# A recommendation tower on one core: a rounding pass, a preparation and the top layers take other places in the step

**Profile.** How to read it: one execution, slowest core, us unless ns; L and a number is a source line. 1 busy time by engine, 2 the same in 40 slices (tenths; PEclk the granted TensorE clock), 3 DMA queues, 4 the chain that set the end, 5 groups by cost and what they waited for, 6 DMA issues and landing times.

```text
span 491.3 us, 6906 instructions
## 1 busy us (share of the span) xinstructions
PE 427.2 (87%) x2406; PEld 277.3 (56%) x2436; DVE 320.4 (65%) x522; ACT 227.9 (46%) x437; POOL 320.5 (65%) x324
## 2 busy tenths in 40 slices
PE   4278877999899989999899999999899999999997
PEld 1044444666466646666466655666456656666696
DVE  3367877577877764577787774677787784477500
ACT  1225555445544544445544545445554445444422
POOL 6777777777777777777777777777777777200000
PEclk9669999999999999999999999999999999999999
DMA  4222212100000000000000000000000000000000
GB/s 141 59 60 61 56 50 56 9 7 7 7 7 8 8 6 7 7 9 6 7 6 8 6 9 6 8 6 8 7 8 7 7 7 7 3 1 1 1 1 0
DMA packets 17644, 8.40 MB, mean 17 GB/s; under 512 B 6565, under 2 KB 16938, under 8 KB 17610
## 3 DMA queue, kind: packets, MB, share of 16 engines
q0 software_dynamic: 10240, 2.58, 6.7%
q1 hardware_dynamic: 7370, 5.39, 3.8%
HBM read 7.94 MB, written 0.00 MB: 16 GB/s over the span
## 4 chain that ended last, share of the span: by engine, by line
PE 48%; POOL 26%; issue 12%; DVE 8%; ACT 4%; DMA 1%; ACTq 0%; POOLq 0%; DVEq 0%
POOL emb L300 26%; PE l_ps L382 11%; PE x_ps L336 8%; PE prod_ps L366 6%; PE z_ps L314 4%; DVE low L663 3%; PE l_ps L403 3%; DVE x L638 3%; PE x_ps L331 2%; PE l_ps L408 2%; PE x_ps L343 2%; ACT high L524 2%; PE l_ps L399 2%; PE x_ps L332 1%; PE x_ps L333 1%
## 5 line engine op out<-in xcount | busy, mean ns | idle before, releaser
L300 POOL DMA_INDIRECT emb<-in_tables,rows_at x320 | 320.3, 1001 | 99.9 <-issue 97.2
L648 DVE TENSOR_TENSOR products<-z_ps,first 128x512 f32<-128x512 f32 x224 | 149.8, 681 | 8.7 <-ACT first L510 7.5
L663 DVE TENSOR_TENSOR low<-products,high 128x512 fp32r<-128x512 f32 x128 | 88.6, 692 | 93.3 <-ACT high L524 93.0
L382 PEld LDWEIGHTS l_ps<-prod,w_sb 128*128 128x128 f32 x624 | 74.8, 192 | 15.1 <-issue 15.1
L524 ACT CAST high<-products 128x512 fp32r<-128x512 f32 x128 | 79.6, 622 | 3.0 <-DVE products L648 2.2
L382 PE MATMUL l_ps<-prod,w_sb 128*128 128x128 f32 x624 | 79.1, 278 | 0.0
L314 PE MATMUL z_ps<-x,select 64*128 64x512 bf16 (+1 forms) x219 | 48.6, 392 | 30.8 <-DVE x L638 25.0
L336 PE MATMUL x_ps<-products,ws_a 128*128 128x512 f32 x128 | 70.8, 637 | 0.4 <-issue 0.2
L545 ACT COPY prod<-prod_ps 128x640 f32<-128x640 f32 x64 | 44.3, 693 | 41.5 <-PE prod_ps L366 41.5
L331 PE MATMUL x_ps<-high,ws_h 128*128 128x512 f32 x128 | 62.6, 489 | 0.6
L366 PE MATMUL prod_ps<-xb,x1t 64*128 64x160 f32 x512 | 52.1, 322 | 2.5 <-ACT x1t L536 2.5
(11 more groups left out here) (56 smaller groups left out, 357.7 us busy)
## 6 DMA issues: line engine op xcount, KB each, us to landing
emb<-in_tables,rows_at POOLq DMA_INDIRECT x320, 2.4
w_sb<-in_w SPq DMA_DIRECT2D x3, 640.0 KB, 4.5
weights<-in_wt SPq DMA_DIRECT2D x2, 512.0 KB, 3.8
w_sb<-in_w SPq DMA_DIRECT2D x1, 576.0 KB, 4.6
select_f<-in_select SPq DMA_DIRECT2D x1, 512.0 KB, 3.5
ws_a<-in_w0a SPq DMA_DIRECT2D x1, 448.0 KB, 4.7
ws_b<-in_w0b SPq DMA_DIRECT2D x1, 448.0 KB, 5.8
idx<-in_ids SPq DMA_DIRECT2D x1, 140.0 KB, 5.7
```

The source lines that it names most:

```text
L300: pool.indirect_dma_start(emb[0:rows, s % EMBS, j, :], None, tables, bass.IndirectOffsetOnAxis(ap=rows_at[0:rows, s, j:j + 1].bitcast(U32) ...
L382: last = nc.tensor.matmul(l2_ps[:, 0:GB], w1_sb[:, m, :], prod[:, g % 2, m, :], start=m == 0, stop=m == NF - 1)
L648: nc.vector.tensor_tensor(products[:, n % RING, :].rearrange("p (b d) -> p b d", d=D), z_bank(c)[:, :].rearrange("p (d b) -> p b d", d=D), ...
L663: nc.vector.tensor_tensor(low[:, i % len(SPLIT), :], products[:, n % RING, :], high[:, i % len(SPLIT), :], ALU.subtract).then_inc(split_lo ...
```

**Timings so far.**

| | us |
|---|---|
| median of 3 runs (lowest, highest) | 493.07 (492.35, 493.99) |
| profiled execution, its own time | 493.11 |
| its span in the trace | 491.3 |
| PE busy | 427.2 (87%) |
| DVE busy | 320.4 (65%) |
| POOL busy | 320.5 (65%) |
| ACT busy | 227.9 (46%) |

**Task.**

```python
e = jnp.stack([tbl_0[ids[:, 0]], ..., tbl_38[ids[:, 38]]], axis=1)     # (1024, 39, 16)
Xi = e; res = []
for W in [W0, W1]:                                                      # (39*39, 128), (39*128, 128)
    z = jnp.einsum('bmd,bnd->bdmn', e, Xi)
    Xi = jnp.einsum('bdp,po->bod', z.reshape(B, D, -1), W)
    res.append(Xi)
z = jnp.sum(jnp.concatenate(res, axis=1), axis=-1)                      # (1024, 256)
h = jnp.concatenate([z, dense_ctx], axis=1)
h = jnp.maximum(h @ W_top1 + b_top1, 0.0)                               # 272 -> 512
h = jnp.maximum(h @ W_top2 + b_top2, 0.0)                               # 512 -> 256
y = h @ W_top3                                                          # 256 -> 1
```

**Modification.** ACT rounds chunk 0 of the next step ahead of its copy of `x1`. DVE's preparation of the next step's entries, one block behind chunk 5 before, now stands in three places: `part_rest` ahead of the low part of chunk 4, `part_low` and `turn_parts` ahead of the products of chunk 6. ACT's `part_high` and `part_mid` stand ahead of the end of fill place 4. The seven blocks of the first two units' top layers are put into two steps each: four blocks in step 12 (places 0, 1, 3, 5) and three in step 16 (places 0, 1, 3); likewise 20 and 24. The third unit keeps its seven blocks in step 28.

```diff
-TOPS = [((0, 1), 12), ((2, 3), 20), ((4, 5), 28), ((6,), None), ((7,), None)]
+TOPS = [((0, 1), {12: 4, 16: 3}), ((2, 3), {20: 4, 24: 3}), ((4, 5), {28: 7}), ((6,), {}), ((7,), {})]
+TOP_FILLS = {4: (0, 1, 3, 5), 3: (0, 1, 3), 7: range(7)}
...
-        def top_layers_in(s):
-
-            return next((u for u, (_, at) in enumerate(TOPS) if at == s), None)
+        def top_block(s, i):
+
+            for u, (_, steps) in enumerate(TOPS):
+                if s in steps and i in TOP_FILLS[steps[s]]:
+                    begin = sum(n for at, n in steps.items() if at < s)
+                    return u, begin + list(TOP_FILLS[steps[s]]).index(i)
+            return None
+
+        def top_blocks_to(s):
+
+            return sum(n for _, steps in TOPS for at, n in steps.items() if at <= s)
...
-                    if g in (2, 4, 6):
-                        pe.wait_ge(mlp_copied, MLP * (g // 2))
+                    if top_blocks_to(GROUP * (g + 1)):
+                        pe.wait_ge(mlp_copied, top_blocks_to(GROUP * (g + 1)))
...
-                if top_layers_in(s) is not None:
-                    top_layers(top_layers_in(s), i)
+                if top_block(s, i):
+                    pe.wait_ge(outs_ready, s // GROUP - 1)
+                    top_layers(*top_block(s, i))
...
             copy_first(0)
+            round_high(0, 0)
             for s in range(STEPS):
-                round_high(s, 0)
                 end_fill(s, 0)
...
                 round_high(s, 4)
-                end_fill(s, 4)
-                round_high(s, 5)
                 if s + 1 < STEPS:
                     part_high(s + 1)
                     part_mid(s + 1)
+                end_fill(s, 4)
                 end_fill(s, 5)
-                round_high(s, 6)
                 end_fill(s, 6)
                 if s + 1 < STEPS:
                     copy_first(s + 1)
+                    round_high(s + 1, 0)
                 copy_x1(s)
...
-            def prepare(s):
-                part_rest(s)
-                part_low(s)
-                turn_parts(s)
-
-            prepare(0)
+            part_rest(0)
+            part_low(0)
+            turn_parts(0)
             for s in range(STEPS):
                 for c in range(CHUNKS):
+                    if c == CHUNKS - 1 and s + 1 < STEPS:
+                        part_low(s + 1)
+                        turn_parts(s + 1)
                     multiply_fields(s, c)
+                    if c == CHUNKS - 2 and s + 1 < STEPS:
+                        part_rest(s + 1)
                     if c:
                         take_low(s, c - 1)
-                    if c == 5 and s + 1 < STEPS:
-                        prepare(s + 1)
-                take_low(s, CHUNKS - 1)
                 spread_x(s)
```

More of the change, by code:

```diff
@@ L570, in end_fill @@
             def end_fill(s, i):
-                if top_layers_in(s) is not None:
-                    end_top(top_layers_in(s), i)
+                if top_block(s, i):
+                    end_top(*top_block(s, i))
                 if i == len(L2_FIELDS) - 1 and layer2_in(s) is not None and s % GROUP == GROUP - 1:
```

**Outcome.** New time over old: 0.9851, so faster.

The changed kernel takes 485.74 us (median of 4 runs, 483.9 to 487.59) against 493.26 us for the kernel before (median of 4 runs, 492.35 to 493.99). The ratio is 0.9851, with a 95% interval of 0.983 to 0.9872: about 7.5 us less.

A forecast was written before the change was run, and what follows sets the result against it. The prediction took TensorE to bound the steps. Gains of 4.6 us from two pairs, 1 from the preparation and about 0.5 from steps bound by DVE led to 487.0 us, range 483.5 to 490.5.

The forecast's parts named there:

- the TensorE work of such a pair: Steps with and without the top blocks, blocks spread over both: 2 x 8.9 + 11.5 = 29.3 us of work.
- the gain of the pairs: Top blocks spread over two steps: 30.5 to 31.7 us against 33.41; two pairs give 3.4 to 5.8, taken as 4.6.
- The preparation in three places: End of ordinary steps: transpose ends about 0.1 us sooner at best, 0 to 2 us over 20 steps, taken as 1.
- The free step 8: Step taken as bound by DVE: gains 0.3 us, part of about 0.5 in all with the first few steps.
- the first few steps: Steps taken as bound by DVE: gain 0.3 us each, about 0.5 in all with free step 8.
- The earlier rounding: ACT's rounding of chunk 0: frees nothing, as chunk 1 still follows the copy of `x1t`.
- The way to slower: Delayed low part of chunk 4 holds TensorE's last products: 0.4 us per ordinary step, 8 in 20, about 496.5; slower 0.05.

**Why the prediction was right, and which terms it sized too small.**

The forecast was 487.0 us with a range of 483.5 to 490.5, and faster by over 0.3% with a chance of 0.88; measured were 485.74 us against 493.26, a ratio of 0.9851.

**The main cause: the split of the top layers fills TensorE's idle time in the free steps.** (Three of four steps hold matmuls of the second cross layer, here called ordinary steps; the fourth, a free step, holds none.) With only the split put into the kernel before, it took 487.64 us against 493.47; in the traces that is 5.33 of the 8.54 us which the whole change gave from step 6 on. A step with seven top blocks and a free step took 21.56 + 11.85 = 33.41 us and showed TensorE idle for 3.18; with the blocks spread over both they take 15.87 + 14.61 = 30.48 us and show 1.13 idle. The other 0.88 us of the 2.93 saved lie in the busy figures, 20.40 + 9.83 = 30.23 us before and 15.71 + 13.64 = 29.35 after for the same matmuls. Some 0.2 of the 0.88 us are a matmul whose record is missing after the change and not before.

The forecast worked out the TensorE work of such a pair as 29.3 us, from an ordinary step less its 3.1 us of second-layer matmuls (8.9 us), and the trace shows 29.35. The free step's own busy figure of 9.83 us would have given too much. About 0.3 us of the difference is a missing record: the trace of the free step has the matmul of `pick_first` (the pick behind which ACT copies `first`), that of the ordinary step and of both steps of the pair after the change has not. The rest is that matmuls follow each other more closely in a well-filled step: for example, the first matmuls on chunks 2 and 3 start 0.23 us apart in the ordinary step 17 and 0.48 in the free step 16.

The Trainium skill says on its page Perfetto Trace Analysis, section Optimization Strategy, that where the most-contended engine changes over time, "performance may be improved by interleaving those regimes in addition to optimizing within each regime." The trace agrees with the gain, 2.93 us for each pair that was mixed. It does not show another engine as the busiest one: TensorE leads in both stretches (20.40 us busy of 21.56; 9.83 of 11.85, with VectorE at 9.74), and what differs is that in the second it waits for the chain through ACT and DVE.

**The term that was too small: the gain of the pairs, by the idle time left in the filled steps.** The forecast kept 0.6 to 1.2 us of idle time in each step and got 3.4 to 5.8 us for two pairs, taken as 4.6; the traces give 5.87 (5.64 with the split alone). The step with three blocks kept 0.97 us, as assumed. The step with four kept only 0.16, which is a missing record and no wait. Its blocks no longer wait for ACT between neighbours (0.6 and 0.3 us before), and one of them stands in place 5 (the sixth of a step's seven), behind the last `multiply_layers`, whose result ACT copies before it prepares the next step's entries, and ahead of the first pick of the next step. There an ordinary step waits, as does the step with three blocks, which has none in place 5. Neither was counted.

**The preparation in three places: right in kind, and again sized too small.** The forecast said that the low part of chunk 4 (the rest that DVE takes of its products) would then stand inside the chain and that TensorE would wait earlier instead, and that the transpose would end 0.1 us sooner at best, 0 to 2 us in all ordinary steps, taken as 1. The trace shows this: an idle stretch of 1.14 us at the step's end became one of 0.55 (for the low part) and one of 0.41 (for the transpose). The forecast read the 1.14 us as one wait; about 0.3 of it, and of the 0.41, is the matmul of `pick_first`, whose record is missing, so the wait went from about 0.8 to 0.55 + 0.1 us. From ACT's start on the high part (`part_high`) to the end of DVE's transpose an ordinary step's trace had 324.38 - 321.75 = 2.63 us before and has 327.46 - 324.95 = 2.51 now. Ordinary steps fell by 0.12 us, 2.33 us in 19 of them. The free step 8 gained 0.51 us and not 0.3. The forecast called it bound by DVE; after the change the chain through it takes about 5.6 us on TensorE, 4.2 on DVE and 1.2 on ACT. Whether the first few steps gained 0.3 us each, as forecast, can't be told, as the granted clock in them differs from one execution to the next. With the new order alone, the top blocks back in one step, the kernel took 490.56 us against 493.47, 2.9 us less.

**What was luck.** Both gains came out above their own ranges (5.87 against 3.4 to 5.8, 2.33 against 0 to 2), and from step 6 on the trace is 8.54 us shorter, not the 6.1 of the forecast's sum. The median fell by 7.5 only. In the traced execution step 2 took 0.53 us more than before, at a granted clock of 0.90 instead of 1.00, and the two slowest of the four executions had the lowest mean clock (0.972). That brought the measured time nearer to the forecast.

**The earlier rounding: nothing, as said.** With ACT's rounding of chunk 0 put back behind the copy of `x1` the kernel took 484.03 us, and every step from 6 on had the same length; its median is 1.7 us lower, which points to the clock: of the two traced executions, 1.14 us apart, this one ran step 2 at a granted clock of 1.00 and in 1.22 us less, the other at 0.90. With the rounding moved ahead, DVE's wait went from chunk 0 (1.63 us) to chunk 1 (1.74 us), whose rounding still stands behind the copy of `x1t`, and that hangs on TensorE.

**The way to slower that did not come.** It was the delayed low part of chunk 4 costing 0.4 us in each ordinary step. The delay is there (0.55 us of TensorE's waiting), but TensorE waited for about 0.8 us at that point already, and mostly the place of the wait changed.

**What was not foreseen:** the step that keeps its seven blocks became 0.17 us longer (21.57 to 21.74). Two waits for ACT between its blocks grew, in the kernel before

```profile
409.95 0.69 PE L399 MATMUL l_ps<-dense_sb,weights 16*128 16x256 f32 x2 [0.56 <-ACT h L562]
...
419.19 1.99 PE L408 MATMUL l_ps<-h,weights 128*128 128x256 f32 x8 [0.33 <-ACT h L565]
```

and after the change

```profile
402.22 0.66 PE L409 MATMUL l_ps<-dense_sb,weights 16*128 16x256 f32 x2 [0.66 <-ACT h L573]
...
411.52 1.96 PE L418 MATMUL l_ps<-h,weights 128*128 128x256 f32 x8 [0.42 <-ACT h L576]
```

0.10 and 0.09 us, which accounts for the loss. The new order is not its cause: with the split alone, where ACT and DVE keep their old order, the step took 21.69 us and had the same two waits:

```profile
403.78 0.67 PE L409 MATMUL l_ps<-dense_sb,weights 16*128 16x256 f32 x2 [0.66 <-ACT h L573]
...
413.07 1.96 PE L418 MATMUL l_ps<-h,weights 128*128 128x256 f32 x8 [0.43 <-ACT h L576]
```

All that this kernel adds to the step is a wait on `outs_ready` ahead of each block on TensorE, so the loss points to that; no run took it out. The split takes waits of this kind away in the other two units, whose blocks have other work between them.

**What to carry to other kernels.**

Look at steps one by one: a kernel that is 87% busy on its main engine can hold a step with 2 us of idle time beside one that is crowded, and moving whole blocks of independent work from the one to the other was here worth about the 3 us that the two showed idle. Count records before you call a gap idle: here a matmul of 0.3 us was missing from most steps, and its weight load gave it away. Count a block's place too: here work put where the main engine waits for a chain through the other engines covered that wait, and blocks with other work between them didn't wait for each other's copies. Moving one instruction ahead of another on an engine with a fixed order gains only if what stands behind it next is not held by the same wait; here one move shifted 1.6 us of waiting by one chunk and changed no step's length.

**What the runs showed of the hardware that was not expected.**

TensorE's granted clock fell in single executions, for one stretch, where other executions of the same instructions kept it. In the trace of the kernel with the order alone, step 28 took 23.32 us instead of 21.74. First the stretch with the lower clock, then the one ahead of it:

```profile
404.83:409.36 4.53, 4.53 (x18) 2.70 (x18) 1.38 (x2) 1.70 (x4) 3.48 (x4) 0.62 0.07 9
402.42:404.83 2.41, 1.75 (x9) 1.00 (x7) 1.29 (x2) 1.50 (x4) 1.80 (x3) 1.00 0.08 6
```

The granted clock (third figure from the end) is a mean of 0.62 over 4.53 us, so a part of them at 1.2 GHz and a part at 2.4. Eight matmuls of `multiply_layers` took 1.44 us there and 0.81 us in the same step of the changed kernel. Ahead of it the engine had been busy for 1.75 of 2.41 us, with a wait of 0.66 us for ACT. The changed kernel has the same wait of 0.66 us in step 28 and kept its full clock, so what makes the difference is open. Such a stretch costs about 1.6 us, as much as the preparation's new order gives in 13 ordinary steps, and single times follow the clock: the four executions of the changed kernel took 483.90 us at a mean granted clock of 0.979, 485.16 at 0.975, and 486.31 and 487.59 at 0.972. That is one reason why the times of one kernel here lie up to 5.4 us apart (487.80 to 493.17 with the order alone); the lengths of steps at full clock, which repeat to 0.02 us, tell small parts of a change apart better.
